# Bias strips of an attention layer: through DRAM, or copied from four SBUF rows

**Trace summary.** How to read it: one execution, slowest core, us unless ns; L and a number is a source line. 1 busy time by engine, 2 the same in 40 slices (tenths; PEclk the granted TensorE clock), 3 DMA queues, 4 the chain that set the end, 5 groups by cost and what they waited for, 6 DMA issues and landing times.

```text
span 93.1 us, 1882 instructions; the slowest of 8 cores (89.4 to 93.1 us)
## 1 busy us (share of the span) xinstructions
PE 84.5 (91%) x707; PEld 50.8 (55%) x707; DVE 58.1 (62%) x145; ACT 57.2 (61%) x88; POOL 36.6 (39%) x51
## 2 busy tenths in 40 slices
PE   4994999999999966899989999999989999999960
PEld 1220655565778845687868676548533464345420
DVE  1034406668797792979897952353999596577810
ACT  2321135897897947678779682303999887866410
POOL 7606640989999815992000000032160005050500
PEclk9999999999999999999999999999999999999997
DMA  0910799995994950000000000000000000000001
GB/s 9 265 41 21 103 132 123 277 315 148 380 301 112 310 222 7 7 0 0 0 0 11 0 7 0 0 0 0 0 0 0 0 7 0 0 0 0 0 0 56
DMA packets 3760, 6.64 MB, mean 71 GB/s; under 512 B 308, under 2 KB 1384, under 8 KB 3752
## 3 DMA queue, kind: packets, MB, share of 16 engines
q1 hardware_dynamic: 3568, 6.38, 27.3%
q10 hardware_dynamic: 184, 0.16, 0.7%
HBM read 6.36 MB, written 0.18 MB: 70 GB/s over the span
## 4 chain that ended last, share of the span: by engine, by line
PE 72%; issue 8%; ACT 7%; DVE 5%; POOL 4%; POOLq 0%; DVEq 0%; ACTq 0%
PE e_bank L721 14%; PE s_bank L712 9%; PE s_bank L843 8%; PE m_bank L742 7%; PE e_bank L900 5%; PE e_bank L677 5%; PE e_bank L626 5%; PE e_bank L679 2%; DVE kept L483 2%; ACT hid L436 2%; POOL v_ext L265 2%; PE s_bank L742 2%; PE m_bank L869 2%; PE e_bank L884 2%; PE s_bank L869 1%
## 5 line engine op out<-in xcount | busy, mean ns | idle before, releaser
L483 DVE CUSTOM_DVE_ANT_0 kept<-s_bank,strip 128x512 f32<-128x512 f32 x32 | 21.5, 689 | 8.3 <-PE s_bank L712 7.6
L368 ACT ACTIVATE kept<-kept,lowest 128x512 f32<-128x512 f32 x32 | 21.8, 721 | 7.1 <-DVE lowest L483 6.9
L721 PE MATMUL e_bank<-const_sb,kept 128*128 128x128 f32 x128 | 19.6, 276 | 0.3 <-ACT kept L368 0.3
L436 ACT ACTIVATE hid<-e_bank 128x1024 f32<-128x1024 f32 (+1 forms) x17 | 15.7, 982 | 3.3 <-PE e_bank L900 3.3
L721 PEld LDWEIGHTS e_bank<-const_sb,kept 128*128 128x128 f32 x128 | 15.1, 140 | 4.3 <-issue 2.3
L712 PE MATMUL s_bank<-k_pack,q_rows 128*128 128x512 f32 x24 | 11.6, 484 | 0.0
L626 PE MATMUL e_bank<-zeros 128*128 128x512 bf16 x30 | 10.5, 495 | 1.2 <-DVE zeros L447 1.2
L742 PE MATMUL m_bank<-probs_t,v_ext 128*32 128x128 f32 x224 | 7.9, 276 | 2.1 <-issue 1.4
L501 DVE COPY probs_t<-e_bank 128x1024 f32<-128x1024 f32 x8 | 9.8, 1219 | 0.0
L334 POOL TENSOR_TENSOR weighted<-weighted 128x512 f32<-128x512 f32 x3 | 3.8, 1282 | 14.3 <-DVE weighted L601 14.3
L900 PEld LDWEIGHTS e_bank<-h_pack,w_pack 64*128 64x128 f32 x64 | 4.8, 184 | 6.7 <-ACT hid L436 3.2
(11 more groups left out here) (145 smaller groups left out, 117.4 us busy)
## 6 DMA issues: line engine op xcount, KB each, us to landing
strip<-bias_rows SPq DMA_DIRECT2D x8, 514.0 KB, 12.8
small_sb<-in_small SPq DMA_DIRECT2D x1, 739.5 KB, 17.5
w_raw<-in_w_rows SPq DMA_DIRECT2D x1, 512.0 KB, 16.8
x_all<-in_x_keys SPq DMA_DIRECT2D x1, 256.0 KB, 4.8
fir<-in_fir SPq DMA_DIRECT2D x1, 192.0 KB, 3.1
const_sb<-in_const ACTq DMA_DIRECT2D x1, 138.0 KB, 3.0
wqk_sb<-in_wqk SPq DMA_DIRECT2D x1, 128.0 KB, 4.5
x_all<-in_x_own SPq DMA_DIRECT2D x1, 128.0 KB, 15.9
```

Of the source, the lines that this page charges most:

```text
L368: nc.scalar.activation(row, row, ACT.Exp, bias=lowest[:, n, a:a + 1], scale=-1.0).then_inc(exp_done, 1)
L436: nc.scalar.activation(hid[:, c, 2 * ep:2 * ep + 2, parts, :].rearrange("p e a q -> p a e q"), e_bank[n % 2][:].rearrange("p (a e q) -> p ...
L483: nc.vector.tensor_tensor_reduce(out=kept[:, n % KEPT, a, :], in0=s_bank[r % RINGS][:], in1=strip[:, 2 * p + a, t:t + S], scale=1.0, scala ...
L721: last = nc.tensor.transpose(e_bank[e % 2][:, (a * KT + j) * 128:(a * KT + j + 1) * 128], kept[:, n % KEPT, a, j * 128:(j + 1) * 128], ident)
```

**Old kernel.**

| what | before |
|---|---|
| median of 3 runs (range) | 95.52 us (95.09 to 96.11) |
| the profiled execution: own time / span of its slowest core | 95.27 / 93.1 us |
| spans of the eight cores | 89.4 to 93.1 us |
| busy: TensorE / VectorE / ScalarE / GpSimd | 84.5 / 58.1 / 57.2 / 36.6 us |
| chain that ended last, share of TensorE | 72% |
| filters `fir`: issued / us to landing | 0.73 / 3.1 us |
| tokens `x_all` (keys): issued / us to landing | 1.33 / 4.8 us |
| issue time of `fir`, `x_all`, `wqk` | 0.55, 0.57, 0.50 us |
| strips: us from issue to landing, min / median / max | 7.3 / 12.8 / 16.3 |
| `small_sb`, `x_all` (own), `w1`: issued | 16.43, 18.48, 19.12 us |
| GpSimd's first operation on `w1` (line 308) starts | 35.95 us |
| GpSimd's idle time ahead of line 315, behind the work on `w1` | 18.9 us |

**Reference program.**

```python
table = jax.vmap(_fir_fft, in_axes=(0, None))(coeffs, proto).T      # 64 positions x 4 filters
idx = jnp.clip(jnp.round(rel * (RES - 1)).astype(jnp.int32), 0, RES - 1)   # rel = |i - j| / 511
pos_bias = jnp.einsum('ijf,hf->hij', table[idx], Wpos)
logits = jnp.einsum('bihd,bjhd->bhij', q, k) * scale + pos_bias[None]      # 16 heads of 8
attn = jax.nn.softmax(logits, axis=-1)
...
x = x + attention(layernorm(x))
x = x + ffn(layernorm(x))       # 16 experts of 64 hidden units, best 2 of each 16-wide part of a token
```

**Patch.** The token load is split in two halves and issued first, with the filters, the constants and the projection weights behind it on the same queue. The layer norm up to the reciprocal root works by halves. The filter matrix is laid out as two halves of 384 columns on 64 partitions each, and the head weights are repeated, so that the two products give each head's row in four partitions of a 64-partition tile. ScalarE copies the first 384 columns to SBUF and VectorE the rest. The DRAM tensor is gone: each head's strip is filled by four transfers from SBUF, each reading one of the four rows and writing 32 partitions. The products' result lies in another PSUM bank, so the wait for its copy moves ahead of the first projection. One warming matmul ahead of the transposes is gone.

```diff
-PARTS = 3
+PARTS = 2
+COPIES = 4
+BROWS = H * COPIES
-WARM = {... "tokens": 3, ...}
+WARM = {... "tokens": 2, ...}
+def bias_row(h, copy):
+    return (h // 2) % 4 + 4 * copy + 16 * (h % 2) + 32 * (h // 8)
...
-        fir = sb("fir", [RES, BIAS])
+        fir = sb("fir", [PARTS * RES, BIAS // PARTS])
-        bias_sb = sb("bias_sb", [32 * PARTS, BIAS // PARTS])
+        bias_sb = sb("bias_sb", [BROWS, BIAS])
...
         @block.sync
+            for half in range(2):
+                sp.dma_start(x_all[:, 2 * half:2 * half + 2, :], ...).then_inc(keys_in[half], 16)
             sp.dma_start(fir[:], fir_in).then_inc(fir_loaded, 16)
-            sp.dma_start(x_all[:, 0:KT, :], ...).then_inc(keys_in, 16)
+            sp.dma_start(const_sb[:], const).then_inc(const_in, 16)
             sp.dma_start(wqk_sb[:]..., wqk).then_inc(wqk_in, 16)
-            for k in (0, 2):
-                sp.dma_start(bias_dram[:, k * width:(k + 1) * width], bias_sb[32 * k:32 * k + H, :]).then_inc(bias_stored, 16)
             def strips(p):
-                rows = bias_dram[2 * p:2 * p + 2, :]
-                sp.dma_start(strip[:, 2 * p:2 * p + 2, :],
-                             bass.AP(tensor=rows.tensor, offset=rows.offset, ap=[[QT, 128], [BIAS, 2], [1, WS]])
-                             ).then_inc(strip_in[p], 16)
-            sp.wait_ge(bias_stored, 16 * PARTS)
+                for a in range(2):
+                    for r in range(COPIES):
+                        row = bias_sb[bias_row(2 * p + a, r):bias_row(2 * p + a, r) + 1, :]
+                        own = slice(r * (128 // COPIES), (r + 1) * (128 // COPIES))
+                        sp.dma_start(strip[own, 2 * p + a, :],
+                                     bass.AP(tensor=row.tensor, offset=row.offset + QT * own.start,
+                                             ap=[row.ap[0], [QT, 128 // COPIES], [1, WS]])
+                                     ).then_inc(strip_in[p], 16)
+            sp.wait_ge(bias_copied, PARTS)
...
         gpsimd
+            for half in range(2):
+                pool.wait_ge(veps_done, half + 1)
+                nc.gpsimd.tensor_tensor(rstd[:, tiles], veps[:, tiles], minus_half[:, tiles], op=ALU.pow)
...
         scalar
-            act.dma_start(const_sb[:], const).then_inc(const_in, 16)
-            nc.scalar.copy(bias_sb[:], p_bias[0:32 * PARTS, 0:BIAS // PARTS]).then_inc(bias_copied, 1)
-            act.dma_start(bias_dram[:, BIAS // PARTS:2 * (BIAS // PARTS)], bias_sb[32:32 + H, :]).then_inc(bias_stored, 16)
+            nc.scalar.copy(bias_sb[:, 0:BIAS // PARTS], p_bias[0]).then_inc(bias_copied, 1)
...
         vector    # statistics, aggregation and veps once for each half, then the four xn tiles, then
+            dve.wait_ge(bias_ready, 1)
+            nc.vector.tensor_copy(bias_sb[:, BIAS // PARTS:], p_bias[1]).then_inc(bias_copied, 1)
...
-                    dve.wait_ge(strip_in[p], 16)
+                    dve.wait_ge(strip_in[p], 2 * COPIES * 16)
...
         tensor
-            nc.tensor.matmul(m_bank[0:RES, 0:32], taps_raw[:, 0:RES], taps_raw[:, TAPS:], ...)
+            for k in range(PARTS):
+                last = nc.tensor.matmul(m_bank[RES * k:RES * (k + 1), 0:BROWS], taps_raw[:, 0:RES], taps_raw[:, TAPS:], ...)
             for k in range(PARTS):
-                last = nc.tensor.matmul(p_bias[32 * k:32 * k + 32, 0:width], taps_h[:], fir[:, k * width:(k + 1) * width], ...)
+                last = nc.tensor.matmul(p_bias[k], taps_h[RES * k:RES * (k + 1), :], fir[RES * k:RES * (k + 1), :], ...)
...
+            pe.wait_ge(bias_copied, PARTS)
             project(0)
```

More of the change, by code:

```diff
@@ L28 @@
          15: "y6 y7 r0 r1 r2"}
-WARM = {"taps": 6, "taps' copy": 1, "filters": 2, "tokens": 3, "tokens' copy": 2, "heads' copy": 2, "layer norm": 14, "units": 2}
+WARM = {"taps": 6, "taps' copy": 1, "filters": 2, "tokens": 2, "tokens' copy": 2, "heads' copy": 2, "layer norm": 14, "units": 2}
 WARM_UNITS = (0, 1, 2, 4)
@@ L75, in layer_kernel @@
     ACT, ALU, AX = mybir.ActivationFunctionType, mybir.AluOpType, mybir.AxisListType
-    bias_dram = nc.dram_tensor("bias_rows", (H, BIAS), f32, kind="Internal").ap()
     stack, early = ExitStack(), ExitStack()
@@ L126, in layer_kernel @@
         wq_rows = sb("wq_rows", [128, G, HG, 32])
-        fir = sb("fir", [RES, BIAS])
-        taps_raw = sb("taps_raw", [FILT, TAPS + 32])
+        fir = sb("fir", [PARTS * RES, BIAS // PARTS])
+        taps_raw = sb("taps_raw", [FILT, TAPS + BROWS])
         w1_raw = sb("w1_raw", [128, E * I])
@@ L131, in layer_kernel @@
         xn_t = sb("xn_t", [128, S])
-        taps_h = sb("taps_h", [RES, 32])
-        bias_sb = sb("bias_sb", [32 * PARTS, BIAS // PARTS])
+        taps_h = sb("taps_h", [PARTS * RES, BROWS])
+        bias_sb = sb("bias_sb", [BROWS, BIAS])
         k_minus = sb("k_minus", [128, 2, S], f32r)
@@ L179, in layer_kernel @@
         p_v = m_bank
-        p_bias = s_bank[2]
+        p_bias = [e_bank[0][0:BROWS, 512 * k:512 * k + BIAS // PARTS] for k in range(PARTS)]
         p_route, p_logits = e_bank[1], s_bank[2][:, 0:OWN]
@@ L185, in layer_kernel @@
         p_h = [s_bank[0][:, 0:OWN], s_bank[1][:, 0:OWN], m_bank[:, 0:OWN], p_t]
-        keys_in, own_in, wqk_in, small_in, const_in = (sem(k) for k in ("keys_in", "own_in", "wqk_in", "small_in", "const_in"))
+        keys_in = [sem(f"keys_in{half}") for half in range(2)]
+        own_in, wqk_in, small_in, const_in = (sem(k) for k in ("own_in", "wqk_in", "small_in", "const_in"))
         fir_loaded, taps_loaded, w1_in = sem("fir_loaded"), sem("taps_loaded"), sem("w1_in")
@@ L190, in layer_kernel @@
         q_rows_zeroed, q_spread = sem("q_rows_zeroed"), sem("q_spread")
-        bias_copied, bias_stored = sem("bias_copied"), sem("bias_stored")
+        bias_copied = sem("bias_copied")
         stats_done, mv_done, veps_done, rstd_done, xn_done = (
@@ L228, in _ @@
         def _(sp):
+            for half in range(2):
+                sp.dma_start(x_all[:, 2 * half:2 * half + 2, :], x_keys.rearrange("(j p) d -> p j d", j=KT)[:, 2 * half:2 * half + 2, :]
+                             ).then_inc(keys_in[half], 16)
             sp.dma_start(fir[:], fir_in).then_inc(fir_loaded, 16)
-            sp.dma_start(x_all[:, 0:KT, :], x_keys.rearrange("(j p) d -> p j d", j=KT)).then_inc(keys_in, 16)
+            sp.dma_start(const_sb[:], const).then_inc(const_in, 16)
             sp.dma_start(wqk_sb[:].rearrange("p a h d -> p (a h d)"), wqk).then_inc(wqk_in, 16)
-            width = BIAS // PARTS
-            sp.wait_ge(bias_copied, 1)
-            for k in (0, 2):
-                sp.dma_start(bias_dram[:, k * width:(k + 1) * width], bias_sb[32 * k:32 * k + H, :]).then_inc(bias_stored, 16)
             def strips(p):
-                rows = bias_dram[2 * p:2 * p + 2, :]
-                sp.dma_start(strip[:, 2 * p:2 * p + 2, :],
-                             bass.AP(tensor=rows.tensor, offset=rows.offset, ap=[[QT, 128], [BIAS, 2], [1, WS]])
-                             ).then_inc(strip_in[p], 16)
-            sp.wait_ge(bias_stored, 16 * PARTS)
+                for a in range(2):
[7 more added lines that the diff above has]
+            sp.wait_ge(bias_copied, PARTS)
             for p in range(H // 2):
@@ L267, in _ @@
             nc.gpsimd.memset(v_ext[:, :, :, HD:HD + 1], 1.0).then_inc(v_ones, 1)
-            pool.wait_ge(veps_done, 1)
-            nc.gpsimd.tensor_tensor(rstd[:, 0:KT], veps[:, 0:KT], minus_half[:, 0:KT], op=ALU.pow).then_inc(rstd_done, 1)
+            for half in range(2):
+                pool.wait_ge(veps_done, half + 1)
+                tiles = slice(2 * half, 2 * half + 2)
+                nc.gpsimd.tensor_tensor(rstd[:, tiles], veps[:, tiles], minus_half[:, tiles], op=ALU.pow).then_inc(rstd_done, 1)
             pool.wait_ge(wqk_in, 16)
@@ L312, in _ @@
             nc.gpsimd.tensor_tensor(w1_pack[:], w1_pack[:].bitcast(f32), w1_raw[:], op=ALU.add).then_inc(w1_packed, 1)
-            pool.wait_ge(veps_done, 2)
+            pool.wait_ge(veps_done, 3)
             nc.gpsimd.tensor_tensor(rstd[:, 0:QT], veps[:, 0:QT], minus_half[:, 0:QT], op=ALU.pow).then_inc(rstd2, 1)
@@ L338, in _ @@
             act.dma_start(taps_raw[:], taps_in).then_inc(taps_loaded, 16)
-            act.dma_start(const_sb[:], const).then_inc(const_in, 16)
             act.wait_ge(taps_ready, 1)
-            nc.scalar.mul(taps_h[:], m_bank[0:RES, 0:32], -1.0).then_inc(taps_copied, 1)
+            nc.scalar.mul(taps_h[:], m_bank[:, 0:BROWS], -1.0).then_inc(taps_copied, 1)
             act.wait_ge(bias_ready, 1)
-            nc.scalar.copy(bias_sb[:], p_bias[0:32 * PARTS, 0:BIAS // PARTS]).then_inc(bias_copied, 1)
-            act.wait_ge(bias_copied, 1)
-            act.dma_start(bias_dram[:, BIAS // PARTS:2 * (BIAS // PARTS)], bias_sb[32:32 + H, :]).then_inc(bias_stored, 16)
+            nc.scalar.copy(bias_sb[:, 0:BIAS // PARTS], p_bias[0]).then_inc(bias_copied, 1)
             act.wait_ge(wqk_in, 16)
@@ L447, in _ @@
```

(38 more changed lines are left out.)

**After the run.** The kernel now needs 20.5% more time.

| what | before | after |
|---|---|---|
| median (range), 4 runs each | 95.81 us (95.09 to 96.32) | 115.22 us (114.69 to 115.75) |
| ratio, 95% interval | | 1.205 (1.192 to 1.217) |
| span of the slowest core | 93.1 us | 113.2 us |
| mean granted clock of TensorE, that core | 0.995 | 0.907 |

The change makes the kernel 19.4 us slower. Parts of the page of the kernel after: busy times, the slices, the chain of waits and the DMA issues.

The account below looks back on a forecast made before the run. The prediction took the kernel's start, then TensorE's chain of waits, as the bound where the change acts. With strips hidden, 95.5 less a 1.1 us gain made 94.4 us, range 93.2 to 97.4.

Parts of the forecast that it names:

- the price of an issue: Filling the strips: 0.40 us for each of 64 issues, 3.2 us a pair of heads, so the strips stay hidden.
- the speed of the reads: Strip transfers from SBUF: reads from one partition might be slow, named only as an alternative within the way to slower.
- The fourth pair: Strips of the fourth pair of heads: issued by 21.0 us, ahead of their first reader at 26.38 less the gain.
- The prediction's way to a slower kernel: Strips: issues at 0.55 us or slow reads, fourth pair near 28, VectorE waits about 3 us, 97.4 us; slower 0.28.
- The gain at the start: Kernel start: tokens loaded first and a halved layer norm start TensorE's transposes earlier, gaining about 1.1 us.
- The normalized tiles: Layer norm at the start: the last normalized tile ready near 7.8 us instead of 10.0.
- the second half of the tokens: Token load at the start: the second half lands at 4.6 us, 1.5 us sooner.
- The first transpose: TensorE at the start: the first transpose starts at 8.1 to 8.4 us instead of 9.31.
- the bias products: TensorE ahead of the transposes: about 1.1 us, after the filters land at about 5.4 us instead of 3.8.
- the strips would start near 8.2: Strip issues: they start near 8.2 us as before, since VectorE's half of the bias copy stands behind the norm.
- the late loads of the last stage: Later stage's loads, issued from about 34 us: late by some 18 us, inside GpSimd's idle 18.9 us.

**Why the prediction was wrong.**

The prediction forecast 94.4 us (93.2 to 97.4); the kernel takes 115.22. The main cause: all packets of a strip transfer read one SBUF partition, and such packets took 375 ns in the mean where those of the kernel before, reading DRAM, took 140. With the same 64 transfers reading a source spread over 32 partitions the kernel took 101.64 us (100.59 to 103.50), 13 to 14 us less. The second cause is the number of issues at the price that each has: with the spread source in 8 transfers over all 128 partitions instead of 64, it took 92.81, about 9 us less again. Both of these kernels write zeros in place of the biases; they measure and are no version to use.

- The step of the prediction that failed was the price of an issue: at 0.40 us each, the eight issues that fill the strips of a pair of heads would take 3.2 us, and every strip would be there in time. It was taken from two stores of 16 rows to DRAM, issued when no strip was in flight. Measured were 0.817 us an issue in the mean and 6.5 us a pair, with the transfer engines 90% busy on slow packets. With the spread source, and the engines 40% busy, an issue still took 0.59 us at the median, where the same transfer from DRAM took 0.42. The prediction priced the issues and left the speed of the reads to half a clause.
- From there the strips could not be hidden. The fourth pair was to be issued by 21.0 us and was at 34.2; its first addition started at 37.70 us, after a wait of 5.35. Five waits of VectorE for strips sum to 19.5 us, a sixth of 3.7 is booked to TensorE.
- The prediction's way to a slower kernel named the right mechanisms, a slower issue or slow reads from one partition, but at 97.4 us: it let the fourth pair be 3 us late once and did not follow the rate to the eighth pair. At 0.55 us, its own price, the 64 issues last 35 us; at the measured price they last 52, and everything behind them shifts.
- The gain at the start was forecast at 1.1 us; in the run whose strips came in time (8 transfers, spread source) it was 2.0 (95% interval of the ratio 0.971 to 0.990). The size was near, the way to it in part luck. The normalized tiles were ready when forecast (7.7 us against 7.8), although the second half of the tokens came at 5.1 and not at 4.6. The first transpose came at 8.85, not 8.1 to 8.4, as the bias products began at 5.7 us and not at 5.4 and took 1.54 us instead of 1.1; that is a gain of 0.46 us and not 0.9 to 1.2. The scores began 1.6 us earlier all the same, 13.54 instead of 15.14, because the first products for keys and queries behind the transposes took 1.4 us instead of 2.5, which the prediction did not have. These are the slowest cores of the two kernels, both with a granted clock of 1.00 in this stretch. Over the eight cores the scores began between 13.0 and 15.3 us before and between 11.8 and 14.4 after; the bias products took 0.86 us on four cores, so their width alone is not the reason, and the first products for keys ran at the quick pace on four cores of the kernel before too. What sets the pace there stays open.
- That the strips would start near 8.2 held (8.19). That this was early enough was not checked: on the slowest core of the kernel before the first strip, at 7.3 us to landing, was just 0.3 us ahead of its first addition, and on four others the addition waited for it. With the strips read from DRAM in 8 transfers, as before, behind the new start, the first addition came at 17.25 instead of 15.79, and the kernel took 97.14 us, 2.4 over the kernel before on that chip. Part of this is TensorE's clock: two cores of that run with the first addition at 17.05 and 17.25 took 92.4 and 95.1 us, the one with a granted clock of 1.00 from 18 to 30 us and the other with 0.72. So without a faster first strip the rest of the change loses too.
- That the late loads of the last stage would cost nothing held, but not as forecast: they were issued at 60.5 us and not from 34, and only because attention itself ended some 20 us later was GpSimd still done with them in time, at 76.1 us, 4.9 us ahead of VectorE.

TensorE's clock added its part. Over the 52 us of strips its granted clock was 0.87 in the mean, with slices near half. It fell after TensorE had stood idle for strips, the first time for 2.02 us ahead of 18.70 us; four transposes then took 1.11 us at the lower level (1.2 GHz) instead of 0.66, and TensorE's busy time rose from 84.5 to 90.8 us. Behind the last wait for a strip the rest of attention took some 1.8 us longer than before, with a granted clock of 0.73 against 1.00. How much of the slower clock ahead of that lies on the path, between waits that would have been longer without it, was not measured apart.

**What to carry to other kernels.**

Before a row is copied to many partitions by DMA from SBUF, ask how many partitions the packets in flight read. Here sixteen engines on one partition got 27 GB/s, several rows in flight got 48 to 80, depending on where the rows lay, and a source spread over 128 partitions got 324, with the same target. So spread the source before adding transfers. Many small transfers need the length of an issue from rows of the same kind of source and target and under the load that they will make, and the sum followed to the last reader, not the fourth. Before an earlier start is counted as a gain, look on every core at what arrives just in time there: here the first strip had 0.3 us to spare on the slowest core and none on four others.

**What the runs showed of the hardware.**

- One SBUF partition read by 16 transfer engines gave 27 GB/s; SBUF to SBUF with partitions spread over 128 gave 324.
- Copies of a row 32 partitions apart, with the heads of a pair one apart, were read more slowly (48 GB/s) than copies 4 apart with the heads 16 apart (80).
- The Trainium skill, "SBUF — State Buffer", section "Door 1: The DMA port swizzle", states that four neighbouring partitions share a port of 27.2 GB/s, and that a partition 32 further on is on the same port. Both results would follow from it in direction; why the change's layout gave 80 GB/s and not more stays unexplained.
- The issue of a transfer of 32 packets took at least 0.58 us from SBUF to SBUF (median 0.59 with a spread source), and from DRAM to SBUF at least 0.35 (median 0.42). Reading SBUF alone is not it: a store of 16 rows from SBUF to DRAM took 0.34 to 0.42. Why was not tried.
- With a first addition at the same time (17.05 and 17.25 us), a core whose TensorE clock was granted in full from 18 to 30 us took 92.4 us and one with 0.72 took 95.1.
